# Slot search, router pieces and rotated differences moved between two engines

## The edit

- The 16 passes `route_count` are replaced: two index searches (`route_find`, 8 wanted counts each) look for the first token at which the running count reaches j + 1, and four small operations (`route_take`) put 2048 where the count is never reached.
- The router's steps are cut into more and smaller ones, now up to step 28 instead of 33, and the turning of the masks moves from unit 5 to unit 8 (`MASKS`), the store of the weights from unit 6 to unit 9.
- `rope_lo` is called by GpSimd from unit 1 on, each call one or two steps behind the rotation it belongs to, and no longer by VectorE. VectorE keeps the calls of unit 0.

```diff
--- before.py
+++ after.py
@@ -52,6 +52,7 @@
 
 EPAIRS = EXPERTS // 2
 E_FIRST = 13
+MASKS = 8
 
 TGROUPS = [(t, j, min(4, t + 1 - j)) for t in range(TILES) for j in range(0, t + 1, 4)]
 NTG = len(TGROUPS)
@@ -146,7 +147,9 @@
             m4 = rb_[:, :].rearrange("p (t c) -> p t c", c=P)
             mt = ra_
             cum = rb_[:, :].bitcast(F16)
-            junk = ra_[:, :].bitcast(F16)
+            want = m8[:, 0:2, :].rearrange("p t k -> p (t k)").bitcast(F16)[:, 0:CG]
+            there = m8[:, 2:4, :].rearrange("p t k -> p (t k)")
+            found = i8[:, 0:2, :].rearrange("p t k -> p (t k)")
             shw = [ra_[:, 0:1024].bitcast(F32), ra_[:, 1024:2048].bitcast(F32), rb_[:, 0:1024].bitcast(F32)]
         with ExitStack() as ex:
             ew = sb("ew", [P, 2 * EROW], where=ex)
@@ -487,10 +490,10 @@
                 pe.matmul(take("CB", 0)[:, 0:DM], ones[:, :], cacc[:, :], start=True, stop=True).then_inc(cbm_done, 1)
 
             def masks(n, half):
-                if n != 5:
+                if n != MASKS:
                     return
                 if half == 0:
-                    pe.wait_ge(m4_ready, 1)
+                    pe.wait_ge(m4_ready, 2)
                 for q in (2 * half, 2 * half + 1):
                     bank = take("MT", q).bitcast(BF16)
                     for i in range(GT):
@@ -704,11 +707,11 @@
                     for p in range(2):
                         sp.wait_ge(rows_out[p], 32)
                     sp.dma_start(y[0:TOK, :], table[0:TOK, 0:DM]).then_inc(y_rows, 16)
-                if n == 6:
+                if n == MASKS + 1:
                     sp.wait_ge(wts_ready, 1)
                     sp.dma_start(table_w[:, :, DM:TROW], sg[:, :, :]).then_inc(wts_out, 16)
                 if n == E_FIRST - 2:
-                    sp.wait_ge(cnt_ready, CG)
+                    sp.wait_ge(cnt_ready, 1)
                     sp.dma_start(counts, cnt[:, :]).then_inc(cnt_out, 16)
                     sp.wait_ge(cnt_out, 16)
                     c_t = counts.rearrange("(g r a) j -> g a j r", g=GROUPS, a=2)
@@ -1061,13 +1064,13 @@
             turned_hi(UNITS - 1, 11)
             out_hi(UNITS - 1, 1)
 
-        def rope_lo(dve, m, i):
+        def rope_lo(eng, m, i):
             if m >= UNITS:
                 return
-            dve.wait_ge(rope_h, 4 * m + i + 1)
+            eng.wait_ge(rope_h, 4 * m + i + 1)
             s = slice((i // 2) * CH, (i // 2 + 1) * CH)
             hi, lo = ((k_h, k_l), (q_h, q_l))[i % 2]
-            dve.tensor_tensor(lo[m % 2][:, s], qb[:, i, :], hi[m % 2][:, s].bitcast(F32), ALU.subtract).then_inc(rope_l, 1)
+            eng.tensor_tensor(lo[m % 2][:, s], qb[:, i, :], hi[m % 2][:, s].bitcast(F32), ALU.subtract).then_inc(rope_l, 1)
 
         def v_lo(dve, n, f):
             if n % 2 or not 0 <= n < UNITS:
@@ -1258,9 +1261,11 @@
                 stepped(dve.tensor_tensor(gg[:, 0:NT * GROUPS], g8[:, :, 0], g8[:, :, 1], ALU.add))
                 other = gs[:, :, :].unsqueeze(2).to_broadcast([P, NT, GROUPS, GROUPS])
                 own = gs[:, :, :].unsqueeze(3).to_broadcast([P, NT, GROUPS, GROUPS])
-                tri = k_sb[:, C_TRI:C_TRI + GROUPS * GROUPS].rearrange("p (a b) -> p a b", a=GROUPS)
                 dve.tensor_tensor(gcmp[:, :, :, :], other, own, ALU.is_gt)
                 stepped(dve.tensor_tensor(geq[:, :, :, :], other, own, ALU.is_equal))
+
+            def route_order():
+                tri = k_sb[:, C_TRI:C_TRI + GROUPS * GROUPS].rearrange("p (a b) -> p a b", a=GROUPS)
                 stepped(dve.tensor_tensor(geq[:, :, :, :], geq[:, :, :, :],
                                           tri.unsqueeze(1).to_broadcast([P, NT, GROUPS, GROUPS]), ALU.mult))
                 stepped(dve.tensor_tensor(gcmp[:, :, :, :], gcmp[:, :, :, :], geq[:, :, :, :], ALU.add))
@@ -1271,8 +1276,8 @@
                 self_g = gg[:, NT * GROUPS:2 * NT * GROUPS].unsqueeze(2).to_broadcast([P, NT * GROUPS, EG])
                 stepped(dve.tensor_tensor(scg, scg, self_g, ALU.mult))
 
-            def route_top():
-                for t in range(NT):
+            def route_top(half):
+                for t in range(half * NT // 2, (half + 1) * NT // 2):
                     ins = dve.max(m8[:, t, :], sc[:, t, :])
                 stepped(ins)
 
@@ -1283,25 +1288,25 @@
                 if half:
                     stepped(dve.tensor_copy(i8f[:, :, :], i8[:, :, :]))
 
-            def route_onehot(half):
+            def route_onehot(k):
                 io = k_sb[:, C_IOTA:C_IOTA + EXPERTS]
-                for k in (2 * half, 2 * half + 1):
-                    ins = dve.tensor_tensor(oneh[:, :, k, :], io.unsqueeze(1).to_broadcast([P, NT, EXPERTS]),
-                                            i8f[:, :, k:k + 1].to_broadcast([P, NT, EXPERTS]), ALU.is_equal)
-                stepped(ins)
+                stepped(dve.tensor_tensor(oneh[:, :, k, :], io.unsqueeze(1).to_broadcast([P, NT, EXPERTS]),
+                                          i8f[:, :, k:k + 1].to_broadcast([P, NT, EXPERTS]), ALU.is_equal))
 
             def route_marks(half):
                 t = slice(half * NT // 2, (half + 1) * NT // 2)
                 stepped(dve.tensor_reduce(mk[:, t, :], oneh[:, t, :, :].rearrange("p t k e -> p t e k"), AX.X, ALU.add))
 
-            def route_four():
-                for g in range(GROUPS):
+            def route_four(half):
+                for g in (2 * half, 2 * half + 1):
                     ins = dve.tensor_copy(m4[:, :, g * EXPERTS:(g + 1) * EXPERTS], mk[:, :, :])
                 ins.then_inc(m4_ready, 1)
 
-            def route_weights():
+            def route_sums():
                 stepped(dve.tensor_tensor(sg[:, :, :], sg[:, :, :], mk[:, :, :], ALU.mult))
                 stepped(dve.tensor_reduce(den[:, :], sg[:, :, :], AX.X, ALU.add))
+
+            def route_weights():
                 stepped(dve.tensor_scalar(den[:, :], den[:, :], 1e-20, None, ALU.add))
                 stepped(dve.reciprocal(den[:, :], den[:, :]))
                 dve.scalar_tensor_tensor(out=sg[:, :, :], in0=sg[:, :, :], scalar=ROUTE_SCALE,
@@ -1312,11 +1317,20 @@
                 dve.wait_ge(mt_ready, NG)
                 stepped(dve.tensor_tensor_scan(cum, mt[:, :], zcol[:, 0:1].to_broadcast([P, TOK]), 0.0, ALU.add, ALU.add))
 
-            def route_count(j):
-                if j:
-                    dve.wait_ge(cnt_ready, j)
-                dve.tensor_scalar(junk, cum, k_sb[:, C_CV + j:C_CV + j + 1], 0.0, ALU.is_le, ALU.add,
-                                  accum_out=cnt[:, j:j + 1]).then_inc(cnt_ready, 1)
+            def route_find(half):
+
+                j = slice(half * CG // 2, (half + 1) * CG // 2)
+                if half == 0:
+                    stepped(dve.tensor_scalar(want[:, :], k_sb[:, C_CV:C_CV + CG], 1.0, None, ALU.add))
+                stepped(dve.max_index(found[:, j], want[:, j], cum))
+
+            def route_take():
+
+                dve.tensor_copy(cnt[:, :], found[:, :])
+                stepped(dve.tensor_tensor(there[:, :], cum[:, TOK - 1:TOK].to_broadcast([P, CG]), want[:, :], ALU.is_ge))
+                stepped(dve.scalar_tensor_tensor(out=cnt[:, :], in0=cnt[:, :], scalar=-float(TOK), in1=there[:, :],
+                                                 op0=ALU.add, op1=ALU.mult))
+                dve.tensor_scalar(cnt[:, :], cnt[:, :], float(TOK), None, ALU.add).then_inc(cnt_ready, 1)
 
             def route_slots():
                 dve.wait_ge(cnt_in, 16 * 3 * GROUPS)
@@ -1339,24 +1353,31 @@
                 elif k == 8:
                     route_groups()
                 elif k == 9:
+                    route_order()
+                elif k == 10:
                     route_mask()
-                    route_top()
-                elif k == 10:
-                    route_index(0)
-                    route_index(1)
-                elif k == 11:
-                    route_onehot(0)
-                    route_onehot(1)
-                elif k < 14:
-                    route_marks(k - 12)
-                elif k == 14:
-                    route_four()
-                elif k == 15:
+                elif k < 13:
+                    route_top(k - 11)
+                elif k < 15:
+                    route_index(k - 13)
+                elif k < 19:
+                    route_onehot(k - 15)
+                elif k < 21:
+                    route_marks(k - 19)
+                elif k < 23:
+                    route_four(k - 21)
+                elif k == 23:
+                    route_sums()
+                elif k == 24:
                     route_weights()
-                elif k == 17:
+                elif k == 3 * MASKS + 1:
                     route_scan()
-                elif 18 <= k < 18 + CG:
-                    route_count(k - 18)
+                elif k == 3 * MASKS + 2:
+                    route_find(0)
+                elif k == 3 * MASKS + 3:
+                    route_find(1)
```

(15 more changed lines are left out.)

## What the kernel has to compute

```python
x = L0_attn_h                                   # (2, 1024, 256)
xn = layernorm(x)
return x + attn(xn) + ffn(xn)

# attn(h): x = layernorm(h) * ln_g + ln_b
q, k = rope(x @ wq.T + bq), rope(x @ wk.T + bk) # 16 heads of 128
v = x @ wv.T + bv
p = softmax(where(causal, -inf, q k^T / sqrt(128)))
return (p @ v) @ wo.T + bo + h
# rope(x) = x * cos + concat(-x[64:], x[:64]) * sin

# ffn(x), N = 2048 tokens, 32 experts in 4 groups of 8, CAP = 64 rows for an expert at most
scores = sigmoid(x @ gate_w.T); sc = scores + gate_bias
# keep the 2 groups with the largest sum of their top 2, then the top 4 experts among them
topk_w = scores[topk_idx] / sum * 2.0
pos = running count of the token's expert, in order of tokens   # rows beyond CAP are dropped
buf[e, pos] = x
h = silu(buf @ w1) * (buf @ w3); y = h @ w2     # per expert
out = sum over a token's 4 experts of topk_w * y, plus the shared expert
```

## Where the time went without the edit

| | before |
|---|---|
| median of 3 runs | 1118.35 us |
| the profiled execution | 1118.84 us |
| its span | 1117.0 us |
| TensorE (PE) busy | 1059.8 us, 95% |
| VectorE (DVE) busy | 846.4 us, 76% |
| ScalarE (ACT) busy | 656.9 us, 59% |
| GpSimd (POOL) busy | 628.8 us, 56% |
| mean granted TensorE clock | 0.984 of full speed |

### Profiler output for the unedited kernel

The page is one execution under the profiler, slowest core; times in us unless marked ns, Lnnn a source line. Parts: engine busy times, 40 slices in busy tenths (PEclk is TensorE's granted clock), DMA queues, the critical chain, the costliest instruction groups (busy, mean ns, idle before and its releaser), DMA issues.

```text
span 1117.0 us, 19039 instructions
## 1 busy us (share of the span) xinstructions
PE 1059.8 (95%) x6738; PEld 929.2 (83%) x6738; DVE 846.4 (76%) x1636; ACT 656.9 (59%) x1448; POOL 628.8 (56%) x530
## 2 busy tenths in 40 slices
PE   3998997898899999999999999999999999999996
PEld 3897887787787878888888989888888988888885
DVE  6867788987889898876666676766767776667786
ACT  4576554555565656656566566655666665656652
POOL 3826453553645554564646675665757576564541
PEclk9899998899999999999999999999999999999999
DMA  6221316211212111322233232332323322222122
GB/s 225 58 62 38 113 32 102 58 34 29 53 34 53 43 43 38 65 70 48 68 81 95 61 81 68 77 78 62 82 67 95 80 73 56 73 66 43 39 62 95
DMA packets 51629, 75.43 MB, mean 68 GB/s; under 512 B 12240, under 2 KB 29008, under 8 KB 51408
## 3 DMA queue, kind: packets, MB, share of 16 engines
q1 hardware_dynamic: 46144, 67.66, 23.0%
q0 software_dynamic: 5392, 6.56, 3.8%
HBM read 33.94 MB, written 10.90 MB: 40 GB/s over the span
## 4 chain that ended last, share of the span: by engine, by line
PE 83%; DVE 11%; POOL 2%; DMA 2%; ACT 1%; issue 1%; SPq 0%; DVEq 0%; ACTq 0%; POOLq 0%
PE ps L282 23%; PE ps L284 22%; PE ps L283 22%; PE ps L406 10%; PE ps L467 2%; DVE nmax L1367 2%; PE ps L396 1%; PE ps L479 1%; DVE acc L1400 1%; DVE q_l L1070 1%; DVE k_l L1070 1%; DMA fin_y<-token_sum 1%; DVE ptr_l L1376 1%; DVE ptd_l L1376 1%; DVE ra_ L1318 1%
## 5 line engine op out<-in xcount | busy, mean ns | idle before, releaser
L1509 POOL TENSOR_TENSOR qb<-qb,k_sb 128x512 f32<-128x512 f32 x128 | 169.9, 1327 | 373.8 <-DMA qs<-qb 373.4
L956 ACT ACTIVATE prob<-ps,nmax 128x128 f32<-128x128 f32 (+7 forms) x256 | 190.3, 743 | 89.1 <-DVE nmax L1367 87.9
L967 ACT ACTIVATE ptd_h<-ps 128x128 fp32r<-128x128 f32 (+3 forms) x256 | 108.5, 437 | 194.1 <-PE ps L406 193.9
L1367 DVE TENSOR_REDUCE nmax<-ps 128x1 f32<-128x128 f32 (+7 forms) x256 | 190.4, 749 | 41.5 <-PE ps L396 40.6
L1513 POOL TENSOR_TENSOR qb<-qb,qs 128x512 f32<-128x512 f32 x128 | 189.5, 1480 | 18.7 <-POOL qs L1510 0.5
L406 PE MATMUL ps<-k_sb,prob 128*128 128x128 f32 x1152 | 179.0, 279 | 9.9 <-DVE ptr_l L1376 6.0
L1510 POOL TENSOR_TENSOR qs<-qs,k_sb 128x512 f32<-128x512 f32 x128 | 174.2, 1361 | 0.0
L1376 DVE TENSOR_TENSOR ptd_l<-ps,ptd_h 128x128 fp32r<-128x128 f32 (+3 forms) x256 | 123.5, 483 | 65.0 <-ACT ptd_h L967 63.7
L282 PE MATMUL ps<-k_h,q_h 128*128 128x512 f32 (+3 forms) x384 | 141.5, 369 | 18.5 <-DVE q_l L1070 16.5
L406 PEld LDWEIGHTS ps<-k_sb,prob 128*128 128x128 f32 x1152 | 136.4, 144 | 24.1 <-issue 12.8
L283 PE MATMUL ps<-k_l,q_h 128*128 128x512 f32 (+3 forms) x384 | 133.5, 348 | 0.0
(11 more groups left out here) (168 smaller groups left out, 2711.1 us busy)
## 6 DMA issues: line engine op xcount, KB each, us to landing
qs<-qb SPq DMA_DIRECT2D x256, 128.0 KB, 2.3
ew<-epack SPq DMA_DIRECT2D x16, 768.0 KB
rqk<-wqk SPq DMA_DIRECT2D x16, 256.0 KB, 3.0
xt<-x SPq DMA_DIRECT2D x4, 512.0 KB, 5.3
rv<-wvp SPq DMA_DIRECT2D x8, 256.0 KB, 4.0
ro<-wop SPq DMA_DIRECT2D x16, 128.0 KB, 2.3
token_table<-xn SPq DMA_DIRECT2D x4, 512.0 KB, 4.9
token_sum<-token_table SPq DMA_DIRECT2D x1, 2048.0 KB, 8.9
```

What stands on the lines that cost most here:

```text
L956: act.activation(prob[:, t % 2, 0:w], score[t % 2][:, 0:w], ACT.Exp, bias=nmax[:, t:t + 1], accum_out=rsum[:, t:t + 1]).then_inc(exp_done, 1)
L967: act.activation(turned(0, t, j0, w), src, ACT.Copy).then_inc(pth_done, 1)
L1367: dve.tensor_reduce(nmax[:, t:t + 1], score[t % 2][:, 0:(t + 1) * P], AX.X, ALU.max, negate=True).then_inc(max_done, 1)
L1509: pool.tensor_tensor(qb[:, i, :], qb[:, i, :], cos_sb[:, c], ALU.mult).then_inc(rope_a, 1)
```

## Expected

The bound was TensorE's idle time from 140 to 455 us, 18.3 + 5.5 us, plus about 8 us of clock, together 32 us. 1118.4 - 32 + 8 = 1094 us; predicted 1095 us, 1085 to 1108 in 8 of 10 cases.

## On the chip

The kernel now needs 2.4% less time.

The kernel takes 1089.49 us after the change, median of 4 runs (1088.07 to 1089.91), against 1118.09 us before (4 runs with the three told above). The ratio is 0.9756 with a 95% interval of 0.9722 to 0.9791: 28.6 us less. The profiled execution took 1089.67 us, its span is 1087.8 us and the mean granted clock 0.998.

The account below looks back on a forecast made before the run.

Parts of the forecast that it names:

- the sum: Whole kernel: 1118.4 us, less 32 us of TensorE idle time and lowered clock, plus 8 us unrecovered, gives 1094 us.
- The ceiling: From 140 to 455 us: at most 32 us to win, TensorE's idle 18.3 + 5.5 us and about 8 us of clock.
- the residue: From 140 to 455 us: 8 of the 32 us stay unrecovered, with scan and searches still blocking VectorE in one piece.
- the start of the stretch: The winnable time was counted only from 140 us on, up to 455 us.
- What moving the differences is worth: From 140 to 455 us: 38 subtractions, 35 us, leave VectorE; TensorE's 14.7 us of waits behind router steps go.
- the smaller pieces: From 140 to 455 us on VectorE: some 65 of 276 us go, the rest comes in smaller pieces; no gain stated.
- The searches: VectorE, 140 to 455 us: 16 counts, 37 us, give way to two searches of 2.3 to 4.5 us each.
- the rival: GpSimd delivers each unit's last subtraction about 1.4 us late, 43 us over 31 units, ending at 1129 us; slower given 0.04.
- Put at 1.4 us: On GpSimd: each subtraction costs about 1.4 us, some 175 us in all, fitting its 373 us wait for swapped rows.
- After 455 us nothing was to be won: After 455 us TensorE is busy 593.8 of 595 us at full clock, so almost nothing can be won.

## Review

### Why the time came in range, and which step of the prediction failed

**The main cause is the cutting of the router's steps on VectorE.** With the router's big steps put back into the changed kernel (the masks turned and the scan run in unit 5 again, the searches in unit 6), it took 1107.99 us against 1115.38 for the kernel before on that chip, a ratio of 0.9933 instead of 0.9756: 0.0177 of 1115 us, some 20 us of 28.6, are gone (14 us between the profiled executions, 1103.91 and 1089.67 us). On that same chip the changed kernel with only its scan cut in two took 1087.58 us, 20.4 us less. The loss lies in the stretch of those steps: attention units 2 to 5 take 141.0 us with big steps and 119.5 with small ones. Big steps of up to 6.6 us (in the kernel before up to 8.7 us) stand in VectorE's list between the maxima and low parts that TensorE needs next. TensorE ran dry for up to 4.5 us at a step, and its granted clock in the stretch was 0.95, against 1.00 with small steps. Of the 21.5 us, 14.4 us are TensorE's idle time (16.3 us against 1.9) and 7.1 us its longer busy time (124.7 us against 117.6).

**The time.** 1095 us (1085 to 1108) was predicted, 1089.5 measured, so 28.6 us were won and not 23.4. Faster was forecast, and it was. That the time came so near is in part luck: the sum counted TensorE's idle time and its lowered clock without asking which of the three edits would end them, and the edit that it named for TensorE's longest waits brought 5 us by itself.

**The ceiling: the residue held, the start of the stretch didn't.** TensorE's idle time and its lowered clock from 140 to 455 us, 32 us together, were taken as the most to be won, and 8 us of it were left unrecovered. After the change TensorE idles 2.7 + 4.2 us there at full clock, close to the 8 us left over. What the sum missed lies before 140 us: units 0 and 1 (88 to 142 us) went from 53.4 to 48.1 us, as VectorE no longer had the differences in them: with the differences moved alone the two units took 48.1 us as well, with them put back 52.0 us.

**What moving the differences is worth: the step that failed.** The prediction held that TensorE's waits for the query differences, 14.7 us behind router steps, would go once GpSimd made them, and named the smaller pieces only in passing. Moved alone, the differences brought 5 us (ratio 0.9954). TensorE's waits for them on VectorE went (13.2 us in units 2 to 5), and it waited there instead for the low parts of the turned exponentials (8.7 us) and of the diagonal ones (2.2 us), and once for GpSimd's difference (3.2 us): 14.1 us. With one query difference called ahead of the router's step on VectorE, and nothing else changed, units 2 to 5 took 139.9 us, within the 137.6 to 144.2 us that the unchanged code took in two traces. The releaser that a wait names was the first call behind the blocker, not the blocker.

**The two help each other.** With steps small, the differences are worth more: put back on VectorE in the changed kernel, they cost 0.0126 of the time, about 14 us by the ratios (0.9882 against 0.9756), 11 us between the profiled executions. They took 3.9 us in units 0 and 1, 4.6 us in units 2 to 5 and 3.9 us in units 6 to 12. Small steps in turn bring only 7.4 us while the differences stay on VectorE (1109.31 to 1101.88 us with the searches in both): they win 13.4 us in units 2 to 5 and lose 7.7 us in units 6 to 12, where the last steps and the scan now stand. So no single split of the 28.6 us holds.

**The searches.** Their price was put at 2.3 to 4.5 us each and is 2.29 us. Alone they brought 5 us (ratio 0.9954), though 37.4 us of counting on VectorE became 4.6 us of searching: from 285 us on the counts were mostly off TensorE's path. In the full change units 6 to 12 show 0.9 us, because the masks and the scan of 4.4 us now stand in unit 8, which takes 34.8 us, where before they stood in unit 5; with the big steps put back, and the masks and the scan with them, units 6 to 12 take 209.3 us instead of 214.5. The scan cut in halves brought unit 8 down to 32.7 us, units 6 to 12 down by 1.5 us, and no difference in the timed runs.

**GpSimd and the rival.** Put at 1.4 us, a difference costs 1.29 us there, and all 124 together 160 us, not 175. TensorE waited for one 0.3 us in all from 140 to 455 us, so the rival, in which GpSimd delivers each unit's last difference late, did not come about. The work fitted into GpSimd's wait for swapped rows, 373 us before and 236 after.

**After 455 us nothing was to be won**, and nothing was: units 13 to 30 took 572.8 us and then 573.1.

### What to carry to other kernels

A side task in an engine's in-order list can cost more by its longest uninterrupted piece than by its total: 33 us of counting in pieces of 2.3 us taken away brought 5 us, and the same router work in shorter steps up to 20. The total counts too: the differences, 0.9 us each on average, cost 14 us when put back on VectorE with the router's steps short. Where a wait names what stands behind a long piece, moving that one call only hands the wait to the next; cut the piece, or free the engine on both sides of it. Moving one call past several others, ask what each of those passed over feeds: here the expert's gate fed TensorE, and units 13 to 30 took 9.7 us more.

### What the runs showed of the hardware

**VectorE and GpSimd hold each other up.** In the kernel before, an addition of 256 columns took 4.15 us on VectorE; the multiplication of as many columns just before it took 0.42 us, and so did the addition itself after the change. VectorE's timeline and then GpSimd's, in the kernel before:

```profile
168.68 0.42 DVE L1264 TENSOR_TENSOR ra_<-ra_,k_sb 128x256 f32<-128x256 f32 x1
169.13 4.15 DVE L1266 TENSOR_TENSOR ra_<-ra_ 128x256 f32<-128x256 f32 x1
```

```profile
168.30 2.17 POOL L1558 DMA_DIRECT2D token_sum<-x  x1
169.68 2.10 POOL L1509 TENSOR_TENSOR qb<-qb,k_sb 128x512 f32<-128x512 f32 x1
170.90 2.09 POOL L1510 TENSOR_TENSOR qs<-qs,k_sb 128x512 f32<-128x512 f32 x1
...
275.67 5.19 POOL L1513 TENSOR_TENSOR qb<-qb,qs 128x512 f32<-128x512 f32 x1
```

The last row is the other way round: while VectorE's scan ran for 4.5 us, a GpSimd addition that takes 1.27 us elsewhere took 5.19. With the big steps put back into the changed kernel, where the scan again met such an addition, it took 5.19 us again.

The rotated differences show it in number. Of the 128 that VectorE made in the kernel before, 24 ran with no GpSimd operation beside them and took 0.67 to 0.69 us each; the other 104 took 0.99 us on average and 2.99 us at most. GpSimd's addition in the rotation took 1.48 us on average before and 1.30 us after the change; it took 1.33 us with the differences alone moved to GpSimd, and 1.45 us in the changed kernel with them put back on VectorE.

The Trainium skill, "SBUF — State Buffer", section "SBUF: two separate sides", says that the two engines share a port pair which one instruction holds whole while the other blocks, and that a VectorE operation with two SBUF inputs is among those concerned when the GpSimd operation reads SBUF. The scan and the addition, 5.19 and 4.15 us, agree in kind. In the 4.15 us a DMA issue of GpSimd ended and two of its products ran, overlapping in the record at 2.10 and 2.09 us, so VectorE was held for longer than one of them; why the second product went first, no run here shows.
